# Graph convolution with gathered rows: a limit on the gathers in flight

### What does this kernel compute?

```python
h = jnp.maximum(_layernorm(x, axis=-1), 0.0)
x_i, x_j = h[dst], h[src]                       # 400000 x 48 each
tmp = jnp.concatenate([x_i, x_j, edge_attr], axis=1)
msg = jax.nn.relu(tmp @ W1 + b1) @ W2 + b2      # hidden 128
out = x + jax.ops.segment_sum(msg, dst, num_segments=12500)
```

### Which lines change?

A gather no longer starts as soon as its step's indices are there: it also waits until the gather two places before it has landed. To make that wait exact, each tile of a slot has a semaphore of its own, where a slot had one for its three tiles. The counter `waited`, which follows a wait, is now raised for every gather. VectorE waits for the three semaphores of a step instead of one.

```diff
+IN_FLIGHT = 2
@@
-        gathered = [sem(f"gathered{u}") for u in range(SLOTS)]
+        gathered = [[sem(f"gathered{u}_{t}") for t in range(STEP_TILES[u % ROUND])] for u in range(SLOTS)]
@@ gather_group(k, it), on GpSimd
                 pool.wait_ge(idx_ready, s + 1)
-                pool.sem_inc(waited)
                 for t in range(step_tiles(k)):
+                    if t >= IN_FLIGHT:
+                        pool.wait_ge(gathered[u][t - IN_FLIGHT], 16 * fills(k, it))
+                    elif k:
+                        pool.wait_ge(gathered[(k - 1) % SLOTS][t - IN_FLIGHT + step_tiles(k - 1)], 16 * fills(k - 1, it))
+                    pool.sem_inc(waited)
                     pool.indirect_dma_start(
                         gath[:, u, t, :], None, b_table,
-                        bass.IndirectOffsetOnAxis(ap=idx[:, u, t:t + 1], axis=0)).then_inc(gathered[u], 16)
+                        bass.IndirectOffsetOnAxis(ap=idx[:, u, t:t + 1], axis=0)).then_inc(gathered[u][t], 16)
@@ add_z(k, it), on VectorE
                 n = step_tiles(k)
-                dve.wait_ge(gathered[u], 16 * n * fills(k, it))
+                for t in range(n):
+                    dve.wait_ge(gathered[u][t], 16 * fills(k, it))
```

### What does the profiler show before the change?

How to read it: one execution, slowest core, us unless ns; L and a number is a source line. 1 busy time by engine, 2 the same in 40 slices (tenths; PEclk the granted TensorE clock), 3 DMA queues, 4 the chain that set the end, 5 groups by cost and what they waited for, 6 DMA issues and landing times.

```text
span 4863.7 us, 86825 instructions
## 1 busy us (share of the span) xinstructions
PE 3781.7 (78%) x18452; PEld 3438.8 (71%) x18452; DVE 2298.9 (47%) x6092; ACT 1679.0 (35%) x6025; POOL 2751.7 (57%) x2916
## 2 busy tenths in 40 slices
PE   3677777777778778887788877888877788878876
PEld 3667677676677777777677776777776677777766
DVE  3654444444445444444444444445444444444443
ACT  2333333333333333333333333333333333333332
POOL 5455555555555555555555555555555555555555
PEclk9977777777777777677766678676677766776775
DMA  4532222222223323222223222322223222222223
GB/s 146 133 80 76 72 75 75 76 75 72 76 73 80 78 75 77 75 77 75 76 76 77 74 77 75 78 76 76 76 75 77 75 77 74 77 74 78 76 75 85
DMA packets 310560, 385.84 MB, mean 79 GB/s; under 512 B 98900, under 2 KB 250261, under 8 KB 309238
## 3 DMA queue, kind: packets, MB, share of 16 engines
q0 software_dynamic: 92864, 187.75, 15.7%
q1 hardware_dynamic: 217238, 195.30, 14.7%
q10 hardware_dynamic: 208, 0.57, 0.1%
HBM read 366.25 MB, written 16.97 MB: 79 GB/s over the span
## 4 chain that ended last, share of the span: by engine, by line
another core or an unknown queue 24%; issue 22%; PE 21%; SPq 11%; ACT 9%; DVE 6%; DVEq 5%; DMA 1%; ACTq 1%; POOL 0%; POOLq 0%
PE ps L1302 6%; PE ps L1321 4%; PE ps L1293 4%; ACT work L693 4%; SPq L430 3%; ACT gath L674 3%; DVEq L1017 2%; SPq L431 2%; SPq L391 2%; SPq L389 2%; DVE gath L1014 2%; ACT deg_diag L667 2%; DVE lhs L1002 1%; PE ps L1341 1%
## 5 line engine op out<-in xcount | busy, mean ns | idle before, releaser
L554 POOL DMA_INDIRECT gath<-b_table,idx x2838 | 2686.7, 947 | 2077.4 <-ACT idx L658 1261.1
L1293 PEld LDWEIGHTS ps<-rhs,lhs 96*128 96x128 f32 x5676 | 1107.7, 270 | 546.6 <-issue 461.6
L1293 PE MATMUL ps<-rhs,lhs 96*128 96x128 f32 x5676 | 1173.9, 364 | 385.7 <-issue 210.5
L1302 PE MATMUL ps<-onehot,gath 128*128 128x48 f32 x5676 | 1032.7, 332 | 521.9 <-ACT gath L674 520.0
L1302 PEld LDWEIGHTS ps<-onehot,gath 128*128 128x128 f32 x5676 | 996.5, 257 | 591.1 <-ACT gath L674 581.2
L1321 PE MATMUL ps<-h_tab,p_hot 128*128 128x480 f32 (+1 forms) x4104 | 1407.0, 483 | 0.0
L1321 PEld LDWEIGHTS ps<-h_tab,p_hot 128*128 128x128 f32 x4104 | 950.4, 254 | 56.0
L658 ACT COPY idx<-src_sb 128x3 int32 (+1 forms) x942 | 183.2, 194 | 2097.6 <-remote 1527.1
L990 DVE TENSOR_TENSOR onehot<-ps,dst_rel 128x144 f32<-128x144 f32 x946 | 285.8, 302 | 1241.4 <-remote 890.5
L1002 DVE TENSOR_SCALAR_CACHE_REDUCE lhs<-nodes 48x384 f32<-48x384 f32 x946 | 577.1, 610 | 86.2 <-issue 22.6
L693 ACT ACTIVATE work<-ps,work 128x80 f32<-128x80 f32 x2508 | 616.4, 395 | 0.0
(11 more groups left out here) (127 smaller groups left out, 1419.9 us busy)
## 6 DMA issues: line engine op xcount, KB each, us to landing
nodes<-dst_row SPq DMA_DIRECT2D x946, 72.0 KB
lhs<-in_edge_t SPq DMA_DIRECT2D x946, 48.0 KB
gath<-b_table,idx POOLq DMA_INDIRECT x2838
rhs<-a_table SPq DMA_DIRECT2D x946, 24.0 KB
work<-key_row SPq DMA_DIRECT2D x57, 256.0 KB
nodes<-dst_row SPq DMA_DIRECT2D x73, 96.0 KB
work<-in_edge_t SPq DMA_DIRECT2D x146, 32.0 KB
b_table<-nodes SPq DMA_DIRECT2D x7, 512.0 KB, 3.8
```

The source lines that it names most:

```text
L554: pool.indirect_dma_start(gath[:, u, t, :], None, b_table, bass.IndirectOffsetOnAxis(ap=idx[:, u, t:t + 1], axis=0)).then_inc(gathered[u], 16)
L1293: mm = nc.tensor.matmul(ps_z[:, k % 2, t * P:(t + 1) * P], lhs[:, u, t * P:(t + 1) * P], rhs[:, u, :], start=True, stop=True)
L1302: mm = nc.tensor.matmul(ps_sum[:, k % FOLD * WIN:(k % FOLD + 1) * WIN], gath[:, u, t, :], onehot[:, u, t, :], start=(t == 0), stop=(t == s ...
```

### What were the times without the change?

| | |
|---|---|
| time, median of 3 runs | 4844.73 us (4843.82 to 4872.49) |
| profiled execution | 4865.62 us, span 4863.7 us |
| busy: TensorE matmul, weight load | 78%, 71% of the span |
| busy: VectorE, ScalarE, GpSimd | 47%, 35%, 57% |
| software (gather) DMA queue | 15.7% of 16 DMA engines |
| gathers | 2838, 947 ns each on GpSimd |

### Did it help?

The edit cost 6.3% of the run time.

The changed kernel took 5161.84 us against 4860.87 us before, medians of 10 runs each: 1.0631 times as long (95% interval 1.0600 to 1.0663). The profiled execution has a span of 5172.5 us, 308.8 us more than before.

The account below looks back on a forecast made before the run. It took the gathers as the beat's path, with no busy engine as bound. Of 2 x 0.4 us added per beat it took 0.5 us on 473 beats, 237 us, giving 5080 us; it predicted 5050 us, between 4650 and 5220.

Parts of the forecast that it names:

- Two in flight is already what the kernel does: GpSimd's gathers: gather t starts 2.5 us after gather t-2, which landed at 2.1 us, so the cap thins no queue.
- The restart of 0.8 us: GpSimd, from a wait's end to the gather's start: 0.8 us, so a gather starts at 2.9 us rather than 2.5.
- 0.5 us on 473 beats: Third and fifth gather of six each 0.4 us later; half to the whole of 0.8 us taken, 237 us in all.
- The strongest way to the other side: Spacing gathers shortens the unnamed pause by 0.5 us per beat, to 4610 us; faster by over 1% given 0.28.
- The gathers as the beat's path before: Middle of the loop: the gathers, not one busy engine, set the 9.78 us beat of two steps.
- The added waits as free: VectorE's added waits on the gathers' semaphores are long satisfied; no time was added for them.

### Why was the prediction right on the time and mis-sized a step?

The forecast was slower, 5050 us between 4650 and 5220. Measured: 5161.84 us.

**Main cause.** With at most two gathers in flight, every gather waits for the landing of the one two places before it, so two gathers take a full round trip. In the traced stretch from 2512.86 to 2521.13 us this is 2.34 to 2.60 us from a gather's start until its landing is seen, 0.03 to 0.21 us until the wait ends, and 0.73 to 0.75 us from there to the start of the gather that waited: 3.30 to 3.36 us for two. Over the whole run it is 3.35 us in the median and 3.53 us in the mean, as 729 of the 2836 distances are over 3.6 us; what makes those longer is not settled. The gathers then run at 1.77 us each (5012.7 us over 2837 gaps) instead of 1.66 us (4695.8 us), and these 316.9 us are the whole of the loss. With three in flight, where three pitches (distances from start to start) of 1.25 us cover the round trip, the kernel took 4927.25 us; with one in flight, 9509.01 us, or 3.31 us per gather.

**"Two in flight is already what the kernel does": missed.** This was the step that was mis-sized. It took a gather as landed where the DMA engines' last burst ended, 2.1 us after its start, and so well under the 2.5 us of two pitches. The wait sees the semaphore, and the traced landings after the change were seen at 2.34 and 2.60 us, with the wait over at 2.55 and 2.63 us. With one gather in flight the median from issue to landing was 2.5 us. So of the 2.5 us of two pitches nothing was left over even before the restart is counted. The Trainium skill, page "Perfetto Trace Analysis", section "DMA Instruction — SWDGE (GPSIMD)", says that the end which the profiler shows of such a DMA is the end of descriptor generation, not of data movement. The trace agrees, with 0.95 us shown and 2.34 to 2.60 us to the landing. The Trainium skill, page "DMA: Bandwidth & Descriptors", section "Anatomy of one DMA — SWDGE (gpsimd) path", puts a fixed 2.0 us on such a DMA, most of it the confirmation of the last write that must come before the semaphore moves; with its 436 GB/s for the 65,536 bytes of a gather (128 rows of 128 floats) that is an estimate of 2.15 us. The trace had 2.34 to 2.60 us, and the trace decides.

**The restart of 0.8 us: right.** It was read off the time from an index copy to the first gather, and the trace after shows 0.73 to 0.75 us between the end of the wait and the start of the gather. Landing and restart together, the prediction had 2.9 us for two gathers; 3.35 us in the median is what they took.

**"0.5 us on 473 beats": near the size by luck.** A beat is two steps of three gathers each, and a pause. The measured loss is 316.9 us over 473 beats, 0.67 us each. But the sum kept the beat's pause, and let only the third and fifth gather of a run pay. Instead, three round trips of 3.35 us take 10.05 us for six gathers, where six pitches of 1.25 us take 7.5 us: 2.55 us more. Distances longer than this add 0.55 us (5012.7 us over 473 beats is 10.60 us). Against it, the pause on ScalarE, VectorE and SyncE went away, 2.43 us per beat (4695.8 us over 473 beats is 9.93 us, less 7.5 us): GpSimd had waited 1261.1 us for indices and waits 73.8 us after. The loss is what is left of large terms on both sides that the sum did not have. By this estimate round trips of 3.35 us throughout would have cost 0.12 us a beat, 57 us in all, and most of the net loss comes of the longer ones.

**The strongest way to the other side, 4610 us if spacing the gathers shortens the pause: its mechanism is real.** With the gathers only spaced out to 1.55 us by a short memset, and no landing waited for, the pause was all but gone and the kernel took 4615.81 us, 0.9456 times as long as before. That this is close to 4610 us is chance: it comes of a pitch of 1.55 us with no pause, and the rival had taken 0.5 us off a beat. The change takes the pause away too, but spaces the gathers to 1.77 us on average, more than the 1.55 us that did it, and the landing sets the pitch.

**The gathers as the beat's path before: borne out as far as it was tried.** Without seven of every nine products of the table picking TensorE did less, and the kernel before took 4845.84 us, 0.6% less. The changed kernel took 5160.0 us without them, 1.0589 times the kernel before against 1.0631 with them, at a granted clock that was lower still (0.560 of full speed). So TensorE's lower granted clock after the change (0.666 against 0.735) and its 326.1 us more of busy time are not what the change costs.

**The added waits as free: not quite.** With as many waits as in the changed kernel, but each on a gather nine places back, long landed, the kernel took 1.33% longer than before (0.84% to 1.83%). Whether this part is paid also in the changed kernel, where the pause it shows in is gone, was not tried. Nor were VectorE's waits long satisfied, as the prediction had it: in the changed kernel VectorE stood 2082.9 us for gathered rows. That need not be a cost of its own, as in the faster kernel with spaced gathers VectorE stood 1450.5 us for them.

### What carries over to other kernels?

A limit of N transfers in flight binds unless N times the pitch exceeds the whole round trip, from a start over the landing as the waiter sees it to the next start: here 3.35 us against N x 1.25 us, so three were nearly free (1.15% longer, with the bookkeeping) and two were not. Take the landing from when a waiter sees it, not from the end of the data burst, and look for waits elsewhere that a limit takes away. Where other engines pause beside transfers that follow each other closely, spacing them by a fixed short delay may do what a limit does without waiting for a landing: here 5.4% faster instead of 6.3% slower.

### What did the runs show of the hardware that was not expected?

While gathers followed each other at 1.25 us, SyncE's own instructions became slow. In the chain of waits of the kernel before, its register and issue steps take 0.7 us each, one after the other, until 2514.40, 2.31 us after the last gather of the run starts (2512.09):

```profile
2510.78 0.71 issue
2511.51 0.71 issue
2512.23 0.71 issue
2512.96 0.72 issue
2513.70 0.70 issue
2514.40 0.98 DMA rhs<-a_table
```

Between two such stretches, from 2505.0 to 2507.3, most of SyncE's steps in the same chain take 0.1 us or less, and none over 0.37 us. ScalarE and VectorE stop in such stretches too, with a releaser that the profile cannot name: ScalarE for 5.11 us from 2519.21 on. At a pitch of 1.55 us this is all but gone (152.0 us of ScalarE's 1527.1 us), and with three in flight at 1.25 us it stays (1410.2 us). What these engines share with the gathers is not settled: whether it is the back-to-back issue on GpSimd or more than two gathers under way (by the 2.60 us of one traced landing, 2.60 over 1.25 is 2.1, over 1.55 it is 1.7) was not separated.

Taking work from TensorE bought it little busy time: with 912 table products instead of 4104 in the kernel after, the granted clock fell from 0.666 to 0.560 of full speed, near the lower of its two levels (1.2 of 2.4 GHz), and its busy time only from 4107.8 to 3629.3 us.
